# K ahead of Q in every pair, and setup work moved within the first pairs

### What is the reference?

```python
mod = (silu(c) @ wmod).reshape(8, 6, 1, -1)
sa, ca, ga, sb, cb, gb = mod[:, 0], mod[:, 1], mod[:, 2], mod[:, 3], mod[:, 4], mod[:, 5]
ga, gb = gate_floor(ga), gate_floor(gb)            # sign(g) * max(|g|, 0.25)
h = layernorm(x) * (1 + ca) + sa
x = x + ga * attn(h)
h = layernorm(x) * (1 + cb) + sb
x = x + gb * experts(h)

# attn: segments of 128 rows, 16 heads of 16 channels
q, k, v = (segments(h @ W + b) for each of Wq, Wk, Wv)
out = softmax(q k' / 4) v
for off in (1, 2):
    for sign in (-1, 1):        # neighbours: every 4th row of k and v of segment n + sign*off
        out += valid * 0.25 * softmax(q kd[n]' / 4) vd[n]
return out @ Wo + bo
# experts: 8 of rank 64, the top two of softmaxed logits: (silu(h Wu) * (h Wv)) Wo, weighted
```

### What does the change do?

K takes Q's place as the first of the two in projection, copy, split and stacking (index n = 0). The first modulation is copied ahead of the splitting of the QKV weights; the modulation matmuls write ps_o in place of ps_m. VectorE's later weights, second modulations, gate rows and the constant rows of the first two ring places come at the end of step -2, the constant rows of the other two at the end of step -1; GpSimd clears those rows in steps -2 and -1, not in -4 and -2. The first scores no longer wait for all the setup; the first exponentials do. The first maxima are sent between the third pair's K and Q.

```diff
@@ -58,9 +58,10 @@
 QKV_LOADS = 8
 CONST_LOADS = 24
 SILU_READY = 3
-QKV_READY = 8
-MODS_READY = 10
+MODS_READY = 5
+QKV_READY = 10
 WEIGHTS_READY = 14
+OTHERS_READY = 29
 SETUP_V = 31
 SETUP_A = 6
 ONEHOT_READY = 6
@@ -220,7 +221,7 @@
         setup_t = sem("setup_t")
         x_loaded = sem("x_loaded")
         res_loaded = sem("res_loaded")
-        stack_in = [sem("q_stacked"), sem("k_stacked")]
+        stack_in = [sem("k_stacked"), sem("q_stacked")]
         v_out = sem("v_out")
         vdil_in = [sem("vdil_in0"), sem("vdil_in1")]
         m_in = [sem("m_in0"), sem("m_in1")]
@@ -382,15 +383,15 @@
 
             def stacks(pair, u, n):
 
-                if pair == 1 and n == 0:
+                if pair == 1 and n == 1:
                     sp.wait_ge(setup_v, WEIGHTS_READY)
-                if pair == 2 and n == 0:
-                    sp.wait_ge(setup_v, SETUP_V)
+                if pair == 2 and n == 1:
+                    sp.wait_ge(setup_v, OTHERS_READY)
                 wait_apart(sp, qk_split, 2 * pair + n + 1, settled)
                 wait_apart(sp, ss_done, 16 * (pair - RING + 1), settled)
                 wait_apart(sp, stack_in[n], 96 * pair, settled)
-                dst = (QS, KS)[n]
-                for blk, part in enumerate((Q_PARTS, K_PARTS)[n]):
+                dst = (KS, QS)[n]
+                for blk, part in enumerate((K_PARTS, Q_PARTS)[n]):
                     sp.dma_start(dst[blk * DK:(blk + 1) * DK, u, :, :, :].rearrange("c j k t -> c j (k t)"),
                                  parts[:, n, part, :]).then_inc(stack_in[n], 16)
 
@@ -427,9 +428,11 @@
                 if on(p + 3):
                     for n in range(2):
                         stacks(p + 3, a, n)
-                        if n == 0 and isinstance(p, int) and p < RING - 1 and on(p + 5):
+                        if n == 0 and p < RING - 1 and on(p + 5):
                             load_x(p + 5, u + 1)
-                if on(p + 1):
+                        if n == 0 and p == -1:
+                            maxima(0, 0, 0)
+                if on(p + 1) and p >= 0:
                     maxima(p + 1, (u + 1) % RING, 0)
                 if on(p - 2):
                     wait_apart(sp, res_done, p - 1, settled)
@@ -484,14 +487,14 @@
                         at = (n * CH + k) * batches
                         for kk in range(CH):
                             col = m * DIM + k * P
-                            mm = nc.tensor.matmul(ps_m[0][:, at:at + batches], mods[:, kk, col:col + P],
+                            mm = nc.tensor.matmul(ps_o[0][:, at:at + batches], mods[:, kk, col:col + P],
                                                   sT_c[:, kk, :], start=(kk == 0), stop=(kk == CH - 1))
                 mm.then_inc(setup_t, 1)
 
             def gate_rows():
                 for n, m in enumerate((2, 5)):
                     for kk in range(CH):
-                        mm = nc.tensor.matmul(ps_m[1][0:batches, n * DIM:(n + 1) * DIM], sT_c[:, kk, :],
+                        mm = nc.tensor.matmul(ps_o[1][0:batches, n * DIM:(n + 1) * DIM], sT_c[:, kk, :],
                                               mods[:, kk, m * DIM:(m + 1) * DIM],
                                               start=(kk == 0), stop=(kk == CH - 1))
                 mm.then_inc(setup_t, 1)
@@ -561,7 +564,7 @@
                 for k in range(CH):
                     for kk in range(CH):
                         mm = split_mm(ps_d[0][:, k * 2 * P:(k + 1) * 2 * P],
-                                      w(512 * n + kk * DIM + k * P, P),
+                                      w(512 * (1 - n) + kk * DIM + k * P, P),
                                       (h_hi[:, kk, :], h_lo[:, kk, :]), kk == 0, kk == CH - 1)
                 mm.then_inc(qkv_done, 1)
 
@@ -633,8 +636,6 @@
 
             def scores_for_max(p, u, t):
                 i, j = divmod(t, HP)
-                if t == 0 and p == 0:
-                    pe.wait_ge(setup_v, SETUP_V)
                 if t == 0:
                     pe.wait_ge(stack_in[0], 96 * (p + 1))
                     pe.wait_ge(stack_in[1], 96 * (p + 1))
@@ -656,6 +657,7 @@
             def scores_for_exp(p, u, t):
                 i, j = divmod(t, HP)
                 if t == 0 and p == 0:
+                    pe.wait_ge(setup_v, SETUP_V)
                     pe.wait_ge(setup_a, SETUP_A)
                     pe.wait_ge(const_in, 16 * CONST_LOADS)
                 if j == 0:
@@ -715,7 +717,7 @@
                         experts_transposed(p - 2, t // 2)
                     if t == 1 and on(p + 3):
                         x_transposed(p + 3, (u + 3) % RING)
-                    if t == 2 and p == -2:
+                    if t == 6 and p == -2:
                         pe.wait_ge(const_in, 16 * CONST_LOADS)
                         modulations(False)
                         gate_rows()
@@ -793,7 +795,7 @@
             def near_copy(p, u, i):
 
                 if i == 0:
-                    act.wait_ge(stack_in[1], 96 * (p + 1))
+                    act.wait_ge(stack_in[0], 96 * (p + 1))
                 wait(act, ss_done, 16 * (p - 3) + 8 * i + 8)
                 seg = 2 * u + i
                 src = view(KS[0:STACK, u, 0, 0, i * P:i * P + 1], [(2 * P, HEADS), (DIL, ND)])
@@ -833,11 +835,13 @@
                                      maxT.bitcast(BF16), ACT.Copy).then_inc(mT_evac, 1)
 
             def qk_copy(p, n):
+                if p == 0:
+                    act.wait_ge(setup_v, QKV_READY)
                 act.wait_ge(qkv_done, 3 * p + 2 * n + 1)
                 wait(act, qk_split, 2 * (p - 1) + n + 1)
                 for k in range(CH):
                     ins = nc.scalar.activation(qk32[:, n, k, :], ps_d[0][:, k * 2 * P:(k + 1) * 2 * P], ACT.Identity,
-                                               scale=(0.25, 1.0)[n], bias=bqk[:, n, k:k + 1])
+                                               scale=(1.0, 0.25)[n], bias=bqk[:, 1 - n, k:k + 1])
                 ins.then_inc(qk_evac, 1)
 
             def high_copy(p, n):
@@ -868,9 +872,8 @@
                         max_evac(p, 1)
                     if t == 4 and on(p + 3):
                         high_copy(p + 3, 0)
-                    if t == 15 and p == -3:
-                        for near in range(2, 4):
-                            near_rows(near)
+                    if t == 2 and p in (-2, -1):
+                        near_rows(p + 4)
                     if t in (0, 2) and on(p - 2):
                         s_copy(p - 2, t // 2)
 
@@ -960,7 +963,7 @@
                 half = CH * batches
                 for n in range(2) if first else range(2, 4):
                     setup_inc(nc.vector.tensor_scalar(modT[:, n * half:(n + 1) * half],
-                                                      ps_m[0][:, n * half:(n + 1) * half],
+                                                      ps_o[0][:, n * half:(n + 1) * half],
                                                       1.0 if n % 2 == 0 else 0.0, None, ALU.add))
 
             def other_weights():
@@ -974,7 +977,7 @@
 
             def gate_rows():
                 raw = gates8[:, 0:2 * DIM]
-                setup_inc(nc.vector.tensor_copy(raw, ps_m[1][0:batches, :]))
+                setup_inc(nc.vector.tensor_copy(raw, ps_o[1][0:batches, :]))
                 setup_inc(nc.vector.tensor_scalar(gtmp[:, 0, :], raw, 0.25, None, ALU.max))
                 setup_inc(nc.vector.scalar_tensor_tensor(out=gtmp[:, 0, :], in0=raw, scalar=0.0, in1=gtmp[:, 0, :],
                                                          op0=ALU.is_ge, op1=ALU.mult))
@@ -984,9 +987,9 @@
                 setup_inc(nc.vector.tensor_tensor(raw, gtmp[:, 0, :], gtmp[:, 1, :], ALU.add))
                 setup_inc(nc.vector.tensor_tensor(gates8[:, 2 * DIM:3 * DIM], gates8[:, 0:DIM], bo8[:, :], ALU.mult))
 
-            def own_rows():
-                dve.wait_ge(setup_p, SETUP_P)
-                for u in range(RING):
+            def own_rows(first):
+                dve.wait_ge(setup_p, SETUP_P if first else SETUP_P - 1)
+                for u in range(first, first + 2):
                     rows = KS[STACK:P, u, :, :, :].rearrange("p j k t -> p (j k t)")
                     setup_inc(nc.vector.tensor_scalar(rows, rows, onehot[STACK:P, OWN:NG], None, ALU.add))
 
@@ -1156,14 +1159,16 @@
 
             def step(p, u):
                 for t in range(16):
-                    if t == 15 and p == -3:
+                    if t == 15 and p == -2:
                         other_weights()
-                    if t == 15 and p == -2:
                         dve.wait_ge(setup_t, 3)
                         modulations(False)
                         gate_rows()
-                        own_rows()
                         block_sums()
+                        own_rows(0)
+                        assert setup[0] == OTHERS_READY
+                    if t == 15 and p == -1:
+                        own_rows(2)
```

(10 more changed lines are left out.)

### What did one profiled run look like?

The page is one execution under the profiler, slowest core; times in us unless marked ns, Lnnn a source line. Parts: engine busy times, 40 slices in busy tenths (PEclk is TensorE's granted clock), DMA queues, the critical chain, the costliest instruction groups (busy, mean ns, idle before and its releaser), DMA issues.

```text
span 2521.6 us, 69335 instructions
## 1 busy us (share of the span) xinstructions
PE 2440.2 (97%) x25064; PEld 2178.7 (86%) x25064; DVE 2110.6 (84%) x5471; ACT 1650.2 (65%) x3559; POOL 1225.6 (49%) x1233
## 2 busy tenths in 40 slices
PE   3799999999999999999999999999999999999997
PEld 2688988988988898898898898898889889889886
DVE  5568888888888888888888888888888888888884
ACT  3456666666766676666666676666666666666652
POOL 5234554554554554555455455455455455545432
PEclk8679999999999999999999999999999999999998
DMA  8535446446535545644644654554554554464410
GB/s 156 76 58 100 75 84 101 79 78 102 85 77 96 89 78 91 99 73 86 100 76 82 102 79 80 100 87 77 94 89 80 89 98 75 85 101 77 73 40 24
DMA packets 226866, 213.69 MB, mean 85 GB/s; under 512 B 47184, under 2 KB 217816, under 8 KB 226528
## 3 DMA queue, kind: packets, MB, share of 16 engines
q1 hardware_dynamic: 226528, 209.26, 49.5%
HBM read 80.90 MB, written 22.37 MB: 41 GB/s over the span
## 4 chain that ended last, share of the span: by engine, by line
PE 94%; DVE 1%; issue 1%; POOL 1%; SPq 1%; ACT 1%; DMA 1%; POOLq 0%; DVEq 0%; ACTq 0%
PE ps_o L688 18%; PE ps_d L471 14%; PE ps_d L472 12%; PE ps_d L473 12%; PE ps_o L699 6%; PE ps_s L668 5%; PE ps_m L650 5%; PE ps_s L670 4%; PE ps_m L652 4%; PE ps_d L611 3%; PE ps_d L551 3%; PE ps_o L706 2%; PE ps_o L692 2%; PE ps_d L603 2%; PE ps_d L582 1%
## 5 line engine op out<-in xcount | busy, mean ns | idle before, releaser
L1043 DVE TENSOR_REDUCE mx<-ps_m 128x16 f32<-128x512 f32 x1024 | 698.1, 683 | 64.5 <-PE ps_m L652 59.3
L820 ACT ACTIVATE probs<-ps_s 128x512 f32<-128x512 f32 x1024 | 592.8, 592 | 155.4 <-PE ps_s L670 152.3
L688 PE MATMUL ps_o<-v_blk,probs 128*128 128x68 f32 x4096 | 660.7, 279 | 1.7 <-DVE o_grp L1061 0.9
L688 PEld LDWEIGHTS ps_o<-v_blk,probs 128*128 128x128 f32 x4096 | 555.2, 194 | 2.4 <-issue 1.1
L650 PE MATMUL ps_m<-KS,QS 96*128 96x128 bf16 x2048 | 345.9, 222 | 26.0 <-ACT KD L802 24.4
L668 PE MATMUL ps_s<-QS,KS 106*128 106x128 bf16 x2048 | 349.3, 224 | 8.2 <-DMA QS<-mT 8.2
L1289 POOL TENSOR_TENSOR s_act<-s_act,wexp 128x512 f32<-128x512 f32 x128 | 133.5, 1043 | 442.5 <-DVE wexp L1126 281.6
L652 PE MATMUL ps_m<-KD,QS 96*128 96x128 bf16 x2048 | 341.5, 220 | 0.0
L670 PE MATMUL ps_s<-QS,KD 106*128 106x128 bf16 x2048 | 341.1, 220 | 0.0
L668 PEld LDWEIGHTS ps_s<-QS,KS 106*128 106x128 bf16 x2048 | 190.5, 100 | 101.0 <-issue 90.0
L1061 DVE TENSOR_TENSOR o_grp<-ps_o,rsum 128x320 f32<-128x320 f32 x512 | 251.6, 491 | 17.5
(11 more groups left out here) (139 smaller groups left out, 6541.3 us busy)
## 6 DMA issues: line engine op xcount, KB each, us to landing
QS<-parts SPq DMA_DIRECT2D x384, 128.0 KB, 4.7
KS<-parts SPq DMA_DIRECT2D x384, 128.0 KB, 6.3
gates<-g_scr SPq DMA_DIRECT2D x64, 384.0 KB, 3.7
v_dil<-v_scr SPq DMA_DIRECT2D x256, 68.0 KB
x_in<-in_L_attn_x_dram SPq DMA_DIRECT2D x64, 256.0 KB, 4.2
x_res<-in_L_attn_x_dram SPq DMA_DIRECT2D x64, 256.0 KB, 2.7
out_dram<-x_res SPq DMA_DIRECT2D x64, 256.0 KB, 4.6
QS<-mT SPq DMA_DIRECT2D x256, 20.0 KB
```

What stands on the lines that cost most here:

```text
L688: mm = nc.tensor.matmul(bank[:, at:at + 4 * VW], pr[:, 1, :], v_blk[:, i, k * HP + j, :, :].rearrange("p g w -> p (g w)"), start=True, sto ...
L820: nc.scalar.activation(probs[:, t % PROBS, :, :, :].rearrange("p k n q -> p (k n q)"), ps_s[t % 2][:, :], ACT.Exp).then_inc(exp_done, 1)
L1043: nc.vector.tensor_reduce(mx[:, i, j, :, :].rearrange("p k s -> p (k s)"), ps_m[t % 2][:, :].rearrange("p (s n) -> p s n", n=ND), AX_X, AL ...
```

### What were the times without the change?

| | |
|---|---|
| time, median of 3 runs | 2523.13 us (2521.34 to 2523.75) |
| the profiled execution, its own time | 2523.38 us |
| span of the profiled execution | 2521.6 us |
| busy: TensorE, VectorE, ScalarE, GpSimd | 2440.2, 2110.6, 1650.2, 1225.6 us |
| chain that ended last: TensorE's share | 94% |

### What was predicted before the run?

TensorE was taken to be fully busy from about 180 us, so only the startup could pay; an earlier third pair's K would move all later work forward about 12 us, giving 2511.5 us, range 2505 to 2519.

### What happened to the run time?

Change in run time: -0.49%.

The changed kernel takes 2511.31 us (median of 9 runs, 2503.69 to 2512.61). The kernel before, in 9 runs that stand beside them, takes 2521.34 us. The ratio is 0.9951, with a 95% interval of 0.9941 to 0.9961: about half a per cent faster. The profiled execution spans 2509.5 us, against 2521.6 us before: 12.1 us less.

What follows compares the result with a forecast made beforehand.

Steps and rivals of the forecast that it cites:

- Only the start can pay, and the lead is kept whole: TensorE, busy 40.00 of every 40 us from about 180 us, idles some 60 before; later work moves forward about 12 us.
- The first projection 5 us sooner: Startup: without the memset beside the first normalisation and the wait behind QKV weights, the first projection starts some 5 us sooner.
- VectorE's block from 39.5 us, the first maximum at 58 us: VectorE's moved setup, roughly 18 us, starts near 39.5 us; first maximum near 58 instead of 64.5 us, 6.5 us gained.
- The third pair's K ends the startup: In the kernel before, the startup's chain waits for the third pair's K to land, until 92.57 us.
- The third pair's K near 80 us: Projected some 8 us sooner and issued ahead of Q's six transfers (about 4.7 us), it should land near 80 us.
- The way to end slower: VectorE's moved block and GpSimd's second split slow each other: first maximum near 70 us, start 6 us late, about 2529 us.

### Why was the prediction right, and where its steps were not?

The forecast was 2511.5 us from 2505 to 2519; 2511.31 us was measured. The main cause of the gain (10.0 us by the medians, 12.1 us by the profiled spans) is that the third pair's K and the first maxima no longer stand behind that pair's Q on SyncE's queue. With Q's transfers put back ahead of both, for that one pair, and all else left as changed, the kernel took 2521.35 us, a ratio of 1.0 to the kernel before; with the order of Q and K (and the place of the first maxima) changed alone and all setup left as it was, it took 2512.48 us. How the gain divides between K and the maxima is not settled. With the maxima alone put back behind Q the kernel took 2512.9 us, so by the medians K's place is worth 8.4 us and that of the maxima 1.6; but in the profiled executions the first exponential came at 92.61 us with both behind Q, at 89.02 with the maxima alone behind it and at 82.58 in the changed kernel, which is 3.6 and 6.4 us.

**Only the start can pay, and the lead is kept whole: right.** From 240 to 2400 us TensorE was busy 2158.73 us before and 2158.72 us after. The transposition that ends the startup came 11.6 us sooner (94.61 to 82.97 us), the second output copy, near 180 us, 12.1 us sooner, and the span shrank by 12.1 us.

**The first projection 5 us sooner: too much, and worth next to nothing.** It came 3.2 us sooner, at 18.01 us in place of 21.22. The normalisation beside the memset did fall from 4.00 to 0.74 us, but then the QKV weights were the gate: VectorE waited 1.79 us for the last of the eight loads behind one semaphore, V's bias, until 12.63 us, and their low parts took 2.77 us where they had taken 1.89, as GpSimd now split h beside them (13.32 us, 1.47 us). Even the 3.2 us went no further. SyncE began the first K transfers at 26.00 us but needed 8.00 us to issue six, where later sets need 3.8; in the kernel before it began its first six at 29.27 us and was through in 4.81. So the third pair's x, next on the queue, was asked for at 34.21 us, against 34.30 before, and read at 39.71 against 40.48. In all six kernels traced it was asked for between 33.96 and 34.53 us, whether the first six began at 26 or at 29 us. What held SyncE is not shown. The busy share of the 16 DMA engines does not explain it: it was 0.93 from 26 to 34 us and 1.15 from 34 to 40 us, where six transfers took 3.81 us.

**VectorE's block from 39.5 us, the first maximum at 58 us: a term mis-sized, 3.5 us gained and not 6.5.** The estimate of 18 us for the block held (43.41 to 61.03 us, 17.6 us). It started late because it stands behind the normalisation of that x, which had won only 0.8 us. The second pair's K was copied at 54.08 us, as forecast (54), but since the block ended last this was not the gate. The order alone had its first maximum at 59.99 us, so moving the setup bought nothing here.

**The third pair's K ends the startup: only one of two waits.** The forecast followed the chain to the landing of K and took it for the end. But K was not alone: in the kernel before, TensorE waited 8.17 us for the first maxima, which SyncE sent behind K, and only 0.46 us more for the copy of K:

```profile
92.97 0.27 PE L668 MATMUL ps_s<-QS,KS 106*128 106x128 bf16 x1 [8.17 <-DMA QS<-mT]
...
94.02 0.27 PE L650 MATMUL ps_m<-KS,QS 96*128 96x128 bf16 x1 [0.46 <-ACT KD L802]
```

An early K alone does not end that wait: with the maxima alone put back behind Q, TensorE waited 8.27 us for them, until 88.39 us, though K was copied at 80.52. The change moves the maxima ahead of Q as well, which the forecast did not price. In the changed kernel neither of them ends the startup; the last constant rows do, until 81.94 us.

**The third pair's K near 80 us: right in the sum (79.40), wrong in its terms.** Forecast were 8 us by earlier projection and 4.7 by going ahead of Q's six transfers. The traces show 5.7 us by earlier work (its first product is copied at 65.72 and not 71.42 us; its input was split 8.5 us sooner, at 58.68 us, but TensorE takes scores first and waited for the first maximum until 61.81), 4.7 us by the place in the queue (issue at 70.68 and not 81.10 us, 10.4 in all), and 2.8 us that were not forecast: with no Q transfers in flight ahead of it, K landed and was copied 4.8 us behind its last issue, where it had taken 7.7. In all six traces the copy came 4.8 us behind the last issue where K went first, and 6.5 to 7.7 us where Q did. Two errors cancelled, which was luck. The terms are not independent either: with K as early as in the change but its transfers behind Q's, the copy came at 91.50 us, only 1.1 us sooner than before, for Q is split behind K and K must then wait for both.

**The way to end slower: the mechanism came, the loss did not.** VectorE's block and GpSimd's split of the second pair did meet: GpSimd's last subtraction again took 4.13 us. VectorE's long subtraction beside it took 3.65 us, as in its old place. In this meeting only GpSimd paid, and on Q, which was not waited for. The Trainium skill, "SBUF — State Buffer", section "Who interferes with whom", says that a VectorE instruction with two inputs in SBUF and a GpSimd instruction that reads SBUF use one shared port, and that the second to start blocks until the first is done. By that rule the later one pays its whole wait, and the trace agrees: GpSimd's subtraction started at 48.99 us inside VectorE's (48.46 to 52.11) and ended at 53.12, 1.01 us behind it; undisturbed it takes 1.15. Later VectorE paid: its second set of constant rows started at 58.77 us behind another subtraction of GpSimd (58.68 to 59.94) and took 2.27 us in place of 1.30. With the moved setup left alone and Q first, GpSimd was idle at that point, and the two sets took 2.61 us together. So the first maximum lost 1 us, and not the 6 us that were feared.

The moved setup, left with Q first, was slower (2529.05 us, ratio 1.0028): the second pair's Q waited for its place until 52.52 us and held K back to 57.15 us on the same queue. So order needs no moved setup, but the moved setup, to do no harm, needs the order. What the moves add to the order is 1.3 us by the spans (2509.5 and 2510.8), and the two intervals overlap.

### What carries over to other kernels?

In a startup, ask which transfers the first full-rate work waits for, all of them, and send them first on their queue: here two landings ended within about 1 us of each other, and the chain of waits named one. What stands ahead of them costs its issue time, and here up to 2.9 us of the landing too. An earlier start of a chain is worth only what the next shared resource lets through: here SyncE's queue took back 2.4 of 3.2 us. And look for what else stands in the same queue before a wait is moved onto one of its entries.

### What did the runs show of the hardware?

- Six transfers of 128 KB took SyncE 8.00 us to issue at 26 us and 3.81 us at 34.77 us. Issue is not a constant, and the busy share of the DMA engines does not foretell it: it was 0.93 from 26 to 34 us and 1.15 from 34 to 40 us.
- TensorE's granted clock moves between its two levels during the startup. Stages of 6 us (TensorE's busy time, then weight loads, VectorE, ScalarE and GpSimd; the granted clock is the number behind GpSimd's, 1.00 being 2.4 GHz and 0.50 being 1.2 GHz; last the DMA engines' busy share and GB/s), first of the kernel before, then of the changed kernel, then with the third pair's Q first:

```profile
132.00:138.00 6.00, 6.00 (x39) 5.94 (x38) 2.82 (x7) 2.73 (x5) 1.46 (x2) 0.50 0.03 10
144.00:150.00 6.00, 6.00 (x70) 5.68 (x70) 3.67 (x8) 4.36 (x12) 2.94 (x3) 1.00 0.03 7
150.00:156.00 6.00, 5.14 (x62) 4.52 (x59) 4.49 (x11) 5.14 (x11) 3.24 (x3) 1.00 0.83 116
156.00:162.00 6.00, 4.89 (x39) 4.21 (x39) 4.83 (x16) 3.27 (x7) 0.70 (x1) 0.64 1.15 153
162.00:168.00 6.00, 6.00 (x30) 4.81 (x28) 2.39 (x13) 2.44 (x6) 2.72 (x3) 0.50 0.92 175
```
```profile
132.00:138.00 6.00, 6.00 (x72) 5.68 (x70) 3.71 (x8) 4.50 (x12) 2.94 (x3) 1.00 0.03 7
144.00:150.00 6.00, 4.90 (x37) 4.26 (x37) 4.65 (x15) 3.28 (x7) 0.69 (x1) 0.62 1.15 154
150.00:156.00 6.00, 6.00 (x32) 4.95 (x29) 2.52 (x13) 2.44 (x6) 2.72 (x3) 0.50 0.89 174
```
```profile
156.00:162.00 6.00, 5.62 (x52) 4.76 (x53) 4.98 (x13) 4.31 (x10) 0.28 (x2) 0.72 1.15 156
162.00:168.00 6.00, 6.00 (x53) 4.88 (x53) 4.86 (x16) 3.30 (x8) 2.72 (x3) 1.00 0.80 166
```

Before, the clock is at 1.00 from 144 us and falls again by 162 us; from 150 to 156 us TensorE had been busy for 5.14 of 6 us, and in the next stage for 4.89. In the changed kernel rise and fall both come 12 us sooner. With the third pair's Q first, the stage from 162 us, low in the kernel before, is at 1.00. There this kernel makes up time: its first copy of a transposed attention output is 11.3 us later than in the changed kernel, the next one 6.6 us. So its span is only 8.2 us longer (2517.7 and 2509.5), although its first exponential is 10.0 us later. The spread between single runs of one kernel goes with the mean granted clock too: the three shortest of the changed kernel (2503.69 to 2505.67 us) had 0.981 to 0.983, the other six (2511.24 to 2512.61 us) 0.978 or 0.979. Which stretch differs in them is not shown, as those three left no trace.
